# A token tower with attention and experts: the prologue run by stages, and two norms scaled on VectorE

### What does this kernel compute?

```python
h = embed[hash(ids)] @ proj_w.T * scale                 # B=8, T=1024, C=256
xn = (h - mean) / sqrt(var + eps)                        # layer norm, no weights
q, k, v = xn @ Wq, xn @ Wk, xn @ Wv                      # low rank, 16 heads of 16, half rotary
h2 = h + (softmax(causal(q k^T) / 4) @ v) @ Wc
x2 = (h2 - mean) / sqrt(var + eps)
scores, idx = top_k(softmax(x2 @ gate_w.T), 2)           # 8 experts, capacity 2560
out = h2 + experts(x2, idx, scores) + shared(x2)
```

### Which lines change?

The embeddings of batches 0 and 1 are both made before norm 0; batch 1 uses the tile `x2` for its input, so that both live side by side. Both projections then follow each other, and the maxima come after them. Norm 1 is done inside projection 0: statistics, variance, root and scaling stand between the steps of VectorE's program. SyncE issues the loads of batch 0's parts (three units) ahead of batch 1's stores of parts. In the prologue, and for the last batch's second norm, VectorE scales the rows in place of GpSimd. The norms inside the batch loop stay on GpSimd. The counters of the steps are split to allow the new order.

```diff
-        f_pe = Steps(sem("front_pe"), ["et0", "et1", "h0", "h1", "h2", "h3", "x0", "x1", "x2", "x3"] + qk
+        e_pe, e_act = (Steps(sem(f"embed_{n}"), ["et0", "et1", "h0", "h1", "h2", "h3"]) for n in ("pe", "act"))
+        f_pe = Steps(sem("front_pe"), ["x0", "x1", "x2", "x3"] + qk
                      + [f"v{k}" for k in range(4)])
-        f_act = Steps(sem("front_act"), ["et0", "et1", "h0", "h1", "h2", "h3", "ln", "rs", "xh0", "xh1", "xh2", "xh3"]
+        f_act = Steps(sem("front_act"), ["xh0", "xh1", "xh2", "xh3"]
                       + behind("hc", "he", "mc", "me") + ["v0", "he3", "v1", "me3", "v2", "v3"])
         norm_steps = [f"ag{t}" for t in range(TILES)] + ["var", "n1", "n2", "n3", "n4"]
-        f_dve = Steps(sem("front_dve"), [f"st{t}" for t in range(TILES)] + norm_steps + ["xl0", "xl1", "xl2", "xl3"]
+        n_dve, n_act = Steps(sem("input_norm"), [f"st{t}" for t in range(TILES)] + norm_steps), Steps(sem("input_root"), ["ln", "rs"])
+        f_dve = Steps(sem("front_dve"), ["xl0", "xl1", "xl2", "xl3"]
                       + behind("rc", "re", "t1", "t2") + ["re3"])
...
+        def input_of(b):
+            return x2 if isinstance(b, int) and b == 1 else hx
...
-                return f_dve, f_act, b + 2, hx, hx
+                return n_dve, n_act, b + 2, hx, hx
...
             front1(0)
-            norm(f_dve, f_act, 0, hx, hx)
+            front1(1)
+            norm(n_dve, n_act, 0, hx, hx)
             front2(0)
-            front1(1)
-            norm(f_dve, f_act, 1, hx, hx)
+            front2(1)
             maxima()
-            front2(1)
...
             def front1(b):
-                alone(sp, f_act.sem, f_act.by("h3", b), waited_sp)
-                sp.dma_start(rows("h", b), hx[:]).then_inc(h_stored.sem, 16)
+                alone(sp, e_act.sem, e_act.by("h3", b), waited_sp)
+                if isinstance(b, int) and b == 1:
+                    sp.wait_ge(h_stored.sem, h_stored.by(0))
+                sp.dma_start(rows("h", b), input_of(b)[:]).then_inc(h_stored.sem, 16)
...
+                if isinstance(b, int) and b == 1:
+                    for q in range(3):
+                        load_aug(0, q)
                 for s in range(4):
                     store(s, 0)
                     if s:
...
             def maxima():
-                for q in range(3):
-                    load_aug(0, q)
                 move_max(0, 0)
...
             def front1(b):
                 if b:
-                    pe.wait_ge(f_act.sem, f_act.end(b - 1))
+                    pe.wait_ge(e_act.sem, e_act.end(b - 1))
                 embed_turn(b)
                 embed(b, None)
 
             def front2(b):
 
-                if isinstance(b, int) and b < 2:
-                    pe.wait_ge(f_act.sem, f_act.by("h3", b))
+                if at_first(b):
+                    pe.wait_ge(e_act.sem, e_act.by("h3", 1))
+                elif isinstance(b, int) and b == 1:
+                    pe.wait_ge(f_act.sem, f_act.end(0))
                 else:
                     pe.wait_ge(b_dve.sem, b_dve.by("a3", b - 2))
                 for n in range(4):
@@ -597,7 +606,7 @@
                     for x in range(4):
                         t = 4 * half + x
                         pe.wait_ge(f_norm.sem, f_norm.by(f"xn{t}", b))
-                        ins = pe.transpose(st[:, n, P * x:P * (x + 1)], hx[:, t, P * ct:P * (ct + 1)], identf[:])
+                        ins = pe.transpose(st[:, n, P * x:P * (x + 1)], input_of(b)[:, t, P * ct:P * (ct + 1)], identf[:])
                     ins.then_inc(f_pe.sem, 1)
...
                     mid_c()
                     if s:
                         mid_e()
+                    if at_first(b) and s == 2:
+                        rsqrt(n_dve, n_act, 1)
...
-            def norm(steps, act_steps, run, src, out):
-                norm_place(steps, run)
-                norm_apply(steps, src, out, range(TILES))
-
...
-            in_order(pool, nothing, norm, front2, nothing, attend, nothing, nothing)
+            in_order(pool, nothing, nothing, front2, nothing, attend, nothing, nothing)
...
-            def norm_input(steps, run):
-                dve.wait_ge(f_act.sem, f_act.by("h3", run))
+            def norm_input(run):
+                for k in range(4):
+                    dve.wait_ge(e_act.sem, e_act.by(f"h{k}", run))
+                    norm_stats(n_dve, run, input_of(run), (2 * k, 2 * k + 1))
+
+            def norm_apply(steps, run, src, out):
+                if steps is n_dve:
+                    dve.wait_ge(h_stored.sem, h_stored.by(run))
+                else:
+                    dve.wait_ge(x2_stored.sem, x2_stored.before(run))
+                done = f_norm if steps is n_dve else b_norm
+                for t in range(TILES):
+                    ts(out[:, t, :], src[:, t, :], mv[:, t, 0:1], rstd[:, t:t + 1], ALU.subtract, ALU.mult).then_inc(done.sem, 1)
 
             def norm(steps, act_steps, run, src, out):
-                if steps is f_dve:
-                    norm_input(steps, run)
-                    norm_stats(steps, run, src, range(TILES))
+                if steps is n_dve:
+                    norm_input(run)
                 norm_var(steps, run)
                 norm_root(steps, act_steps, run)
+                norm_apply(steps, run, src, out)
 
             def front2(b):
                 for k in range(4):
@@ -1080,6 +1098,14 @@
                     tt(rot[:, s % 2], st[:, bank[1], :], cos[:, cols], ALU.mult).then_inc(f_dve.sem, 1)
...
                     tt(rot_b[:, s % 2], st[:, bank[2], :], sin[:, cols], ALU.mult).then_inc(f_dve.sem, 1)
+                    if at_first(b):
+                        if s == 0:
+                            norm_input(1)
+                        elif s == 1:
+                            norm_var(n_dve, 1)
+                        elif s == 3:
+                            norm_root(n_dve, n_act, 1)
+                            norm_apply(n_dve, 1, input_of(1), input_of(1))
                 rest_of_rot(3)
...
                 if new is not None:
-                    for k in range(4):
-                        dve.wait_ge(f_act.sem, f_act.by(f"h{k}", new))
-                        norm_stats(f_dve, new, hx, (2 * k, 2 * k + 1))
+                    norm_input(new)
...
```

More of the change, by code:

```diff
@@ L555, in _ @@
             pe.wait_ge(const_made, 4)
-            for steps in (f_pe, m_pe, t_pe, a_st, a_pv, b_pe):
+            for steps in (e_pe, f_pe, m_pe, t_pe, a_st, a_pv, b_pe):
                 pe.sem_inc(steps.sem, steps.free)
@@ L565, in embed_turn @@
                         ins = pe.transpose(st[:, half, P * x:P * (x + 1)], emb[:, 4 * half + x, :], identf[:])
-                    ins.then_inc(f_pe.sem, 1)
+                    ins.then_inc(e_pe.sem, 1)
             def embed(b, old):
                 for k, bank in enumerate((2, 3, 0, 1)):
-                    pe.wait_ge(f_act.sem, f_act.by("et0" if k < 2 else "et1", b))
+                    pe.wait_ge(e_act.sem, e_act.by("et0" if k < 2 else "et1", b))
                     if old is not None:
@@ L670, in attend @@
                     if left >= UB + 2:
-                        pe.wait_ge(f_act.sem, f_act.by("h3", b + 2))
+                        pe.wait_ge(e_act.sem, e_act.by("h3", b + 2))
                     if not at_first(b):
@@ L762, in between @@
                         if new is not None and n >= 2:
-                            pe.wait_ge(f_act.sem, f_act.by(f"et{bank}", new))
+                            pe.wait_ge(e_act.sem, e_act.by(f"et{bank}", new))
                         for x in range(4):
@@ L770, in between @@
                     if new is not None:
-                        pe.wait_ge(f_act.sem, f_act.by("h0", new))
+                        pe.wait_ge(e_act.sem, e_act.by("h0", new))
                     pe.wait_ge(b_act.sem, b_act.by("p2", old))
@@ L786, in _ @@
             act.wait_ge(first_loaded, 16 * 3)
-            for steps in (f_act, a_exp, a_out, b_act):
+            for steps in (e_act, n_act, f_act, a_exp, a_out, b_act):
                 act.sem_inc(steps.sem, steps.free)
@@ L793, in embed_turn @@
                 for k in range(2):
-                    act.wait_ge(f_pe.sem, f_pe.by(f"et{k}", b))
-                    a(embT[:, BANK * k:BANK * (k + 1)], st[:, k, :], ACT.Copy).then_inc(f_act.sem, 1)
+                    act.wait_ge(e_pe.sem, e_pe.by(f"et{k}", b))
+                    a(embT[:, BANK * k:BANK * (k + 1)], st[:, k, :], ACT.Copy).then_inc(e_act.sem, 1)
             def embed(b):
                 for k, bank in enumerate((2, 3, 0, 1)):
-                    act.wait_ge(f_pe.sem, f_pe.by(f"h{k}", b))
-                    a(hx[:, 2 * k:2 * k + 2, :].rearrange("p t c -> p (t c)"), st[:, bank, :], ACT.Identity,
-                      scale=scale[:, 0:1]).then_inc(f_act.sem, 1)
+                    act.wait_ge(e_pe.sem, e_pe.by(f"h{k}", b))
```

(15 more changed lines are left out.)

### What does the profiler show before the change?

The page is one execution under the profiler, slowest core; times in us unless marked ns, Lnnn a source line. Parts: engine busy times, 40 slices in busy tenths (PEclk is TensorE's granted clock), DMA queues, the critical chain, the costliest instruction groups (busy, mean ns, idle before and its releaser), DMA issues. The chain is left out here.

```text
span 2365.5 us, 34764 instructions
## 1 busy us (share of the span) xinstructions
PE 2067.4 (87%) x13253; PEld 1335.5 (56%) x13253; DVE 1429.1 (60%) x2745; ACT 1059.8 (45%) x1556; POOL 846.3 (36%) x1119
## 2 busy tenths in 40 slices
PE   4689999999999999999999999569968998999890
PEld 4435454464563463464464443448757887888680
DVE  3386777677777768777767782272214454544463
ACT  1306746647647646646646656321113343433110
POOL 2404235245245235334333223236760100000777
PEclk9759999999999999999999999779988999999895
DMA  3335425525525524524534322146654333332786
GB/s 103 98 61 120 104 64 119 127 71 120 120 72 112 120 77 107 131 80 93 131 95 105 82 57 89 58 140 221 206 189 160 103 130 124 108 107 90 249 245 199
DMA packets 185378, 283.19 MB, mean 120 GB/s; under 512 B 22940, under 2 KB 152604, under 8 KB 178972
## 3 DMA queue, kind: packets, MB, share of 16 engines
q1 hardware_dynamic: 170876, 245.30, 37.5%
q0 software_dynamic: 14336, 35.67, 5.1%
HBM read 145.79 MB, written 135.00 MB: 119 GB/s over the span
## 5 line engine op out<-in xcount | busy, mean ns | idle before, releaser
L1097 DVE TENSOR_REDUCE mx<-sm 128x1 f32<-128x512 f32 (+3 forms) x1216 | 741.3, 656 | 171.0 <-PE sm L637 160.2
L884 ACT ACTIVATE prob<-st 128x1024 f32<-128x1024 f32 (+3 forms) x768 | 593.2, 810 | 315.2 <-PE st L683 308.7
L637 PE MATMUL sm<-ka,qa 96*128 96x128 bf16 (+3 forms) x2304 | 449.0, 286 | 27.5 <-DMA ka<-qk_parts 16.4
L987 POOL TENSOR_SCALAR_AFFINE_SELECT prob<-prob 128x256 f32<-128x256 f32 x512 | 207.7, 408 | 635.3 <-ACT prob L884 630.7
L683 PE MATMUL st<-qa,ka 99*128 99x512 bf16 (+3 forms) x1536 | 388.0, 336 | 35.2 <-ACT prob L884 16.8
L637 PEld LDWEIGHTS sm<-ka,qa 96*128 96x128 bf16 x2304 | 191.1, 100 | 332.2 <-DVE mx L1097 206.9
L698 PE MATMUL pv<-prob,v 128*32 128x512 f32 (+3 forms) x3072 | 330.8, 504 | 3.3 <-POOL prob L987 2.8
L683 PEld LDWEIGHTS st<-qa,ka 99*128 99x128 bf16 x1536 | 130.9, 100 | 196.7 <-ACT prob L884 66.6
L1555 POOL DMA_INDIRECT room<-expert_out,idx x128 | 129.5, 1012 | 136.5 <-DMA expert_out<-eo 98.0
L961 POOL TENSOR_TENSOR parts<-prob,parts 128x512 bf16<-128x512 f32 x64 | 73.7, 1167 | 250.2 <-ACT parts L827 246.9
L1533 POOL DMA_INDIRECT queues<-row,idx x128 | 127.9, 1000 | 58.0 <-issue 33.9
(11 more groups left out here) (214 smaller groups left out, 3671.9 us busy)
## 6 DMA issues: line engine op xcount, KB each, us to landing
qk_parts<-parts SPq DMA_DIRECT2D x64, 384.0 KB, 2.6
ka<-qk_parts SPq DMA_DIRECT2D x192, 128.0 KB, 7.9
queues<-zero SPq DMA_DIRECT2D x32, 640.0 KB, 3.4
xg<-queues SPq DMA_DIRECT2D x40, 512.0 KB, 4.3
expert_out<-eo SPq DMA_DIRECT2D x40, 512.0 KB, 2.9
qa<-qk_parts SPq DMA_DIRECT2D x32, 384.0 KB, 4.9
h_rows<-hx SPq DMA_DIRECT2D x8, 1024.0 KB, 4.4
qa<-qk_parts SPq DMA_DIRECT2D x32, 256.0 KB, 5.7
```

The source lines that it names most:

```text
L637: ins = pe.matmul(sm[:, max_bank(k), w * x:w * (x + 1)], qa[0:AUG, slot, hh, P * i:P * (i + 1)], ka[0:AUG, slot, hh, k0:k0 + w], start=par ...
L884: a(prob[:, n % 4, :, off:BANK], st[:, 2 * p:2 * p + 2, off:BANK], ACT.Exp).then_inc(a_exp.sem, 1)
L987: nc.gpsimd.affine_select(out=at, in_=at, compare_op=ALU.is_ge, fill=0.0, base=0, pattern=[[0, 2], [1, P]], channel_multiplier=-1).then_in ...
L1097: nc.vector.tensor_reduce(mx[:, heads[0]:heads[-1] + 1, i, part], sm[:, max_bank(k), 0:w * len(heads)].rearrange("p (h k) -> p h k", k=w), ...
```

### How long did it take before?

| | before |
|---|---|
| time, median of 3 runs | 2364.91 us (2361.86 to 2365.64) |
| the profiled execution | 2367.3 us, span 2365.5 us |
| TensorE (PE) busy | 2067.4 us, 87% |
| VectorE (DVE) busy | 1429.1 us, 60% |
| ScalarE (ACT) busy | 1059.8 us, 45% |
| GpSimd (POOL) busy | 846.3 us, 36% |
| mean granted clock of TensorE | 0.934 |

### What was expected?

The prediction took the change to act only in the first 200 us and at the tower's end, with the steady loop untouched. It summed 2364.9 - 7.5 (tower's end) + 0 (prologue) = 2357 us, range 2338 to 2364.

### Did it help?

Change in run time: -0.86%.

| | before | after |
|---|---|---|
| median of the runs | 2364.32 us (2361.86 to 2365.64, 4 runs) | 2343.01 us (2341.25 to 2347.99, 4 runs) |
| ratio | | 0.9914, 95% interval 0.9902 to 0.9927 |
| span of the profiled execution | 2365.5 us | 2346.3 us |
| TensorE busy | 2067.4 us | 2063.5 us |
| VectorE busy | 1429.1 us | 1438.0 us |

The kernel became 21.3 us faster by the medians, 20 us by the ratio. The profiled execution of the changed kernel was the slowest of its four, at 2347.99 us, so its trace shows 19.2 us of the gain.

The account below looks back on a forecast made before the run.

Parts of the forecast that it names:

- The tower's end: End of the tower: eight scalings of 9.65 us on GpSimd take about 3.0 us at most on VectorE; 7.5 us gained.
- Projection 0: Prologue: gains some 2 us from a faster norm, loses about as much to norm 1's work, still ends near 100 us.
- The stall: Projection 1: batch 1's stores queue behind batch 0's loads; first store lands near 137 us, not 111, so projection ends near 152.
- The two alternatives: Prologue: stores wait only for the loads' issue, about 2341 us; or TensorE returns at clock 0.50, 2369 us.
- a stall of 8 us: Projection 1: stores wait only for the issue of the loads, till 118 us; kernel time about 2341 us.
- a slower kernel: After the stall TensorE returns at clock 0.50, projection 10 us longer, attention near 211, 2369 us; chance of slower 0.07.
- The prologue's gain: Start to attention: the gain from projection 1 following at once is eaten by the queue, 0 to 3 us either way.
- the forecast 199: Prologue's end: projection 1 ends near 152 us and 47 us of maxima follow, so attention begins near 199 us.
- at a better granted clock: Maxima after projection 1: 47 us at a better granted TensorE clock than the 0.50 of before.
- maxima that end at 174 us: Prologue with nothing in projection 1's way: it ends near 127 us, maxima near 174, 24 us gained; not expected.
- the alternative of 2341 us: Prologue: if stores wait only for the loads' issue (till 118 us), the stall is 8 us and the time about 2341.
- the prologue's term: The prologue's share in the forecast sum: 0 us, give or take 3 us.

### Why was the prediction right in its direction, and which of its steps were wrong?

**The measured outcome and its main cause.** 2357 us was predicted, in a range of 2338 to 2364; 2343.01 us was measured: inside the range, but with some 2.6 times the gain that was forecast. The gain of about 20 us comes from two places that add up: with only the last norm's scaling moved to VectorE the kernel went from 2363.5 to 2354.4 us (8 us by the ratio, bounds 5 and 11), and with only the new prologue to 2352.0 us (12 us, bounds 8 and 15). In the prologue embed 1 no longer stands alone between the stages (6.8 us) and TensorE no longer waits 16.4 us for the first unit's parts. Its share is what is left of that after a new wait: ScalarE stood still for 19.95 us while the loads of batch 0's parts filled the DMA engines. With one unit's loads ahead of the stores in place of three, that wait fell to 3.85 us and the kernel took 2329.7 us.

**The tower's end: right.** Predicted were 7.5 us from moving eight scalings of 9.65 us to VectorE. They took 2.67 us there, 0.33 us each where 0.38 was taken as a bound, and 7.0 us went off the path. With that part alone the kernel gained 8 us, with 5 and 11 as bounds, which holds both figures. In that profiled execution the tower's end became shorter by another 1.9 us, as TensorE was granted a higher clock (0.86 and 0.99 for 4 us in place of 0.50) in the logits' matmuls.

**Projection 0: right in its balance.** Some 2 us from a faster norm were to be given back to the work of norm 1 inside the projection. From the first embedding copy to the end of the projection it took 50.9 us before (ScalarE's last value copies end at 100.3) and 51.1 us after (101.9). The faster norm was worth more than the 2 us: the scaling itself took 7.0 us less. But embed 1 now stands ahead of norm 0's root on ScalarE, which the prediction did not count, and the scaling started 4.1 us later; its end came 2.9 us sooner, and what followed it took 3.1 us longer.

**The stall: right that it comes, wrong about what makes it.** The prediction held that batch 1's stores would stand behind batch 0's loads in one queue, that the first store would land near 137 us and that this would hold up projection 1. ScalarE did wait, until 133.96 us. In the changed kernel the store's packets did run behind the loads. But the step that makes the common queue the reason failed. With the stores issued by ScalarE into another queue, the first one at 110.55 us, ScalarE still waited 16.73 us, until 129.9, and the kernel took 2342.7 us, as long as the changed one. The cause is the amount of load transfer that fills the 16 DMA engines ahead of and beside the store: with three units ahead ScalarE waited 19.95 us, with one unit 3.85 us.

**The two alternatives.** The prediction also named a stall of 8 us and a time of 2341 us, if the stores waited only for the issue of the loads. The measured time is close to that number, but by luck: the issue ended at 117.6 us and ScalarE waited until 133.96. For a slower kernel it named a TensorE that comes back at half clock and makes the rest of the projection 10 us longer. TensorE did come back at 0.50 (133 to 138 us), but it had 0.92 in the next 5 us, and the rest of the projection took 14.2 us, not 25.

**The prologue's gain: mis-sized.** The prediction set it at zero, give or take 3 us, and it measured 6.9 us in the trace (5.5 us on the clock of the trace, where the first copy came 1.4 us later than before). The first store was put at 137 us and landed at 134. The loads were through near 131 and not 134: they filled the DMA engines for 26 us where 30 were taken. Before, they took some 32 us, with a 1 MB store of rows issued just ahead of them that the new order has long done. The rest of the projection was put at 15 us and took 14.2. From there to attention 47 us of maxima were put and 46.4 passed. These three terms, 3.0, 0.8 and 0.6 us, bring attention from the forecast 199 to 194.60. The maxima themselves, which begin 1.7 us before the projection ends, took 48.5 us, so the 47 "at a better granted clock" was too little: the mean clock was 0.61 in them, against 0.53 before, when they took 49.1. These are the windows of the maxima, before and after:

```profile
124.17:173.28 49.11, 45.46 (x162) 16.71 (x161) 46.28 (x81) 0.00 (x0) 0.00 (x0) 0.53 0.34 56
```

```profile
146.50:194.99 48.49, 42.56 (x155) 15.19 (x155) 45.97 (x83) 1.99 (x4) 1.28 (x2) 0.61 0.23 42
```

VectorE was busy for 46.3 of 49.1 us and for 46.0 of 48.5 us, so a better clock could take off 2 to 3 us at most.

One sum of the prediction is off as well: maxima that end at 174 us, with nothing in the way, would be 26 us ahead of the 200 at which attention began, and not 24. No term of the forecast time hangs on it but the alternative of 2341 us.

**The balance of the holes.** Before, the prologue had two things that the new order takes out: embed 1 alone on the path, from 101.05 to 107.8 us, and TensorE's wait of 16.4 us for the first unit's parts. Together these are 23 us. The new hole took 19.95 us, of which 1.5 us was an idle time that was there before. That leaves about 5 us, and 6.9 us was measured. Putting the loads behind the stores removes the new hole and brings the old one back: 15.57 us of waiting for the first maxima, 2347.7 us, and a prologue of 143.4 us against 143.8.

**What stays open.** The traces tie 14 us to the change, 7 at each end, and 20 were measured. Between the two profiled executions, 19.2 us apart, the rest is 2.0 us in the loop and 4.6 us in routing and experts, less the 1.4 us by which the first copy came later. Neither of these stages was changed. From the start of the routing to the end the seven profiled kernels took 823.4 to 828.1 us, in no order with the change. In the loop the profiled executions differ by up to 8.6 us, all of it in TensorE's busy time (1180.4 us before, 1172.3 us with the new prologue alone, 1179.2 us with the full change) while VectorE and ScalarE are equal. Of the five profiled kernels with the new order of stages, four had a loop of 1235.4 to 1236.8 us and the full change one of 1242.1; the two with the old order had 1244.0 and 1241.2. Executions of one kernel differ as much: with the last norm's change alone, eight took 2352.4 to 2355.5 us at a mean granted clock of 0.938 to 0.940, and two took 2361.9 and 2362.8 us at 0.934. Whether the new prologue makes the shorter loop more likely, or it was chance, no run here settles. The forecast time was missed by some 14 us; the traces give about 7 of them to the prologue's term, and the rest is not explained.

### What carries over to other kernels?

When transfers are issued earlier, count their transfer time and not only their issue: here three units' loads kept the DMA engines full for some 26 us, and a store that freed a single buffer landed behind them in their own queue, and in another its last packet came only some 2 us before their end. Put ahead only what the next stage needs at once, here one unit of three, and let the rest run beside the computing that follows. And compare the hole that an order removes with the hole that it opens: the prologues with all loads first and with all stores first came out within 0.4 us of each other in the traces, and only the split order was clearly shorter than both, by 12 us.

### What did the runs show of the hardware that was not expected?

- A store in a queue of its own was not served first. Its first packet is seen between 117.5 and 118 us, some 7 us after its issue at 110.55, while the loads filled the 16 engines (DMA share 1.04 and 1.03 in the windows from 108 to 118 us). From then on both queues moved packets in equal numbers (113 and 114 in 3 us), with 1.05 KB against 4.9 KB each.
- In the changed kernel the granted clock of TensorE was 0.50 (1.2 GHz) in the maxima while TensorE was busy for 5.00 of 5.00 us (window 158 to 163 us), after 1.00 at the end of the projection (143 to 148 us). In the run with one unit ahead the projection had no long hole before the maxima, and the clock fell all the same: 1.00 from 123 to 128 us (TensorE busy 3.99 us of 5), 0.90 to 133 us (busy 3.29 us) and 0.50 to 138 us (busy 4.75 us). The maxima took 48.5 us with the long hole ahead of them and 49.4 us without it; VectorE was busy for 46.0 and 46.5 us of these.
